# Eight images through four attention layers: steps moved between VectorE, ScalarE and GpSimd, and a new order of steps

**Trace summary.** How to read it: one execution, slowest core, us unless ns; L and a number is a source line. 1 busy time by engine, 2 the same in 40 slices (tenths; PEclk the granted TensorE clock), 3 DMA queues, 4 the chain that set the end, 5 groups by cost and what they waited for, 6 DMA issues and landing times.

```text
span 114.9 us, 3871 instructions
## 1 busy us (share of the span) xinstructions
PE 107.8 (94%) x1519; PEld 83.5 (73%) x1519; DVE 83.0 (72%) x200; ACT 75.6 (66%) x222; POOL 62.9 (55%) x117
## 2 busy tenths in 40 slices
PE   6899999999999979999999999999999899899990
PEld 4479888868886757779676669567666668699980
DVE  0187674666872487668958989989998998998622
ACT  0555497859918989483878598556777587387650
POOL 7952447297871236765303843189988804905800
PEclk9999999999999999999999999999999999999998
DMA  3990000000000000000332000452254332360352
GB/s 22 364 330 0 0 6 3 0 3 0 0 6 0 0 3 6 0 0 5 90 80 60 0 6 23 140 82 38 69 137 51 94 93 79 32 65 0 99 184 94
DMA packets 13473, 6.49 MB, mean 57 GB/s; under 512 B 9360, under 2 KB 12816, under 8 KB 13456
## 3 DMA queue, kind: packets, MB, share of 16 engines
q1 hardware_dynamic: 12336, 4.93, 17.8%
q10 hardware_dynamic: 1120, 1.33, 4.1%
HBM read 4.68 MB, written 1.57 MB: 54 GB/s over the span
## 4 chain that ended last, share of the span: by engine, by line
PE 70%; DVE 8%; POOL 7%; DMA 5%; ACT 4%; issue 2%; ACTq 1%
PE bank L773 9%; PE bank L828 9%; PE bank L865 7%; PE bank L792 6%; DMA x_all<-in_x_dram 5%; PE bank L812 5%; PE bank L879 4%; POOL prob L378 4%; PE bank L855 4%; PE bank L764 3%; PE bank L896 3%; PE bank L757 3%; PE bank L802 3%; PE bank L825 2%; DVE prob L668 2%
## 5 line engine op out<-in xcount | busy, mean ns | idle before, releaser
L378 POOL TENSOR_TENSOR prob<-prob,inv 128x512 f32<-128x512 f32 x16 | 16.8, 1075 | 9.3 <-DVE inv L678 9.2
L478 ACT ACTIVATE prob<-bank,negmax 128x256 f32<-128x256 f32 (+1 forms) x48 | 19.2, 412 | 1.9 <-POOL negmax L357 1.0
L828 PE MATMUL bank<-probT,v 128*128 128x256 f32 x64 | 17.2, 394 | 0.1
L773 PE MATMUL bank<-packed,xT 128*128 128x128 f32 (+1 forms) x96 | 15.0, 280 | 0.6 <-DVE xT L649 0.6
L773 PEld LDWEIGHTS bank<-packed,xT 128*128 128x128 f32 x96 | 13.1, 191 | 3.0 <-issue 2.6
L828 PEld LDWEIGHTS bank<-probT,v 128*128 128x128 f32 x64 | 10.9, 189 | 3.5 <-issue 1.4
L500 ACT ACTIVATE prob<-prob 128x512 f32<-128x512 f32 x16 | 9.8, 630 | 4.1 <-DVE prob L668 4.1
L485 ACT ACTIVATE probT<-bank 128x512 f32<-128x512 f32 x16 | 9.5, 596 | 4.2 <-PE bank L812 3.9
L504 ACT ACTIVATE probT<-bank 128x512 f32<-128x512 f32 x16 | 9.2, 594 | 3.8 <-PE bank L865 3.7
L666 DVE TENSOR_REDUCE negmax<-bank 128x8 f32<-128x512 f32 x16 | 10.9, 683 | 0.9 <-PE bank L855 0.8
L459 ACT ACTIVATE v<-bank 128x256 f32<-128x256 f32 (+1 forms) x24 | 8.9, 387 | 3.9 <-PE bank L773 3.9
(11 more groups left out here) (103 smaller groups left out, 224.0 us busy)
## 6 DMA issues: line engine op xcount, KB each, us to landing
kdiag<-k_rows SPq DMA_DIRECT2D x32, 64.0 KB, 2.2
out_dram<-x_all SPq DMA_DIRECT2D x8, 128.0 KB, 1.9
x_all<-in_x_dram SPq DMA_DIRECT2D x2, 256.0 KB, 4.3
x_all<-in_x_dram ACTq DMA_DIRECT2D x2, 256.0 KB, 5.2
vdiag<-v_rows SPq DMA_DIRECT2D x8, 64.0 KB, 3.0
packed<-in_pack_dram ACTq DMA_DIRECT2D x1, 384.5 KB, 5.7
k_rows<-kT SPq DMA_DIRECT2D x4, 64.0 KB, 1.6
v_rows<-vt SPq DMA_DIRECT2D x4, 64.0 KB, 1.8
```

What stands on the lines that cost most here:

```text
L378: nc.gpsimd.tensor_tensor(p, p, inv[g][:, h, :].unsqueeze(2).broadcast_to([128, HEADS, KEYS]), ALU.mult)\
L478: last = nc.scalar.activation(prob[g][:, t, 0:keys], psum(f"scores{layer}", g)[:, keys * t:keys * t + keys], ACT.Exp, bias=negmax[g][:, t, ...
L773: last = mm(ps[:, wide * t:wide * t + wide], xT[g][:, 128 * t:128 * t + 128], weights, start=True, stop=True)
L828: last = mm(ps[:, 0:TOK], vals[:, k, 0:C], probT[g][:, 0, TOK * k:TOK * k + TOK], start=k == 0, stop=k == TILES - 1)
```

**Timings so far.**

| what | before |
|---|---|
| median of 3 runs | 116.95 us (116.83 to 117.25) |
| the profiled execution | 116.91 us |
| its span in the profile | 114.9 us |
| TensorE (PE) busy | 107.8 us |
| VectorE (DVE) busy | 83.0 us |
| ScalarE (ACT) busy | 75.6 us |
| GpSimd (POOL) busy | 62.9 us |
| granted TensorE clock, mean | 0.997 |

**Reference program.**

```python
def reference(x, ...):                    # x: 8 images of 16 x 16 tokens, 128 channels, float32
    # layer 0: group norm (16 groups), then attention over all 256 tokens
    xn = (xg - mean) * rsqrt(var + EPS)   # mean and var over (H, W, 8 channels of the group)
    h = xn * gamma + beta
    x = h + softmax((h @ wq + bq) @ (h @ wk + bk).T * C ** -0.5) @ (h @ wv + bv)
    # layer 1: attention within each row of 16 tokens
    x = gamma1 * (softmax(relu(x @ Wq + bq) @ relu(x @ Wk + bk).T) @ (x @ Wv + bv)) + x
    # layer 2: attention over all 256 tokens, 16 query channels
    x = gamma2 * (softmax((x @ Wb) @ (x @ Wc).T) @ (x @ Wd)) + x
    # layer 3: 8 heads; keys and values from a 3 x 3 average pool with stride 2 (64 tokens)
    qt = (x @ w_q + b_q).reshape(BS * N_HEADS, H * W, -1)      # a plain reshape
    kt = (pool(x) @ w_k + b_k).reshape(BS * N_HEADS, H * W // 4, -1)
    vt = (pool(x) @ w_v + b_v).reshape(BS * N_HEADS, H * W // 4, -1)
    return (softmax(qt @ kt.T / 4) @ vt).reshape(BS, H, W, -1) @ w_o + b_o + x
```

**Change tried.**

- **The group norm.** The difference of two averaging matrices (`avg_less`) is made once; TensorE then puts out the deviations of the half means and the means themselves in five small matmuls in place of one, and adds the variances in two in place of one. VectorE copies and squares, in place of reducing, subtracting, squaring and adding. The shift becomes one instruction for each image, and an image's normalisation waits for its own.
- **The loads.** All four loads of the images are issued from SyncE, ahead of the weights, and the weights wait until the first images have landed; ScalarE issues only the first constants.
- **Shares.** `qk0` of images 0 to 2 goes to ScalarE; `q3` of images 0, 1, 4 and 6 to VectorE; the scaling of layer 0 for images 4, 6 and 7 to VectorE; that of layer 2 for images 0 to 5 to GpSimd; the clearing of the key buffers is dealt anew.
- **Layer 3, images 4 to 7.** GpSimd adds the two halves of each head's 64 exponentials (`halves3`), and VectorE sums 32 instead of 64.
- **New orders** for all five engines, with one zero matmul more ahead (33 for 32) and two more behind (9 for 7).

```diff
-warm:15 xT:0@0 warm:1 xT:2@1 mean:0@2 xT:4@3 warm:2 xT:6@1 var:0@3 fuse:0@2 warm:7 mean:2@2 warm:7 v0:0@1 var:2@0
...
-probT3a:5@3 x3:2@7 y3:2 probT3b:4@3 probT3b:5@2 x3:7@5 y3:3 x3:4@3 pv3:4@2 pv3:5@4 y3:4 probT3a:7@4 probT3b:7@1 x3:5@6
-x3:6@7 probT3a:6@3 y3:5 probT3b:6@0 pv3:7@3 pv3:6@0 y3:7 y3:6
...
+warm:15 xT:0@0 warm:1 xT:2@1 warm:2 mean:0@2 warm:2 xT:4@3 warm:1 var:0@1 warm:1 xT:6@4 warm:2 fuse:0@3 warm:6 mean:2@3 warm:3 qk0:0@4
+var:2@0 v0:0@1 qk0:1@2 v0:1@0 scores0:0@3 scores0:1@0 v0:2@1 qk0:3@2 qk0:5@4 qk0:4@5 scores0:3@2 v0:4@3 qk0:2@0 v0:3@5
...
+probT3b:0@2 probT3b:1@5 scores3:4@16 kv3:6@2 scores3:5@45 pv3:1@1 q3:6@0 probT3a:3@1 fill:6 probT3b:3@6 x3:0@1 q3:7@7
+probT3a:2@6 probT3b:2@2 pv3:3@7 pv3:0@5 fill:3 scores3:6@67 scores3:7@52 probT3a:4@0 y3:0 x3:6@6 probT3a:5@4 pv3:2@0
...
+x3:4@4 y3:3 probT3b:4@5 x3:1@7 x3:2@0 y3:1 x3:7@3 probT3b:5@2 x3:5@5 pv3:4@1 pv3:5@2 probT3a:6@1 y3:5 y3:4 y3:2
+probT3b:6@5 probT3a:7@1 probT3b:7@0 pv3:6@5 pv3:7@0 y3:6 y3:7
...
-o2:7 scores3a:2 o2:6 scores3b:2 sums3:3 sums3:2 kv3:4 kv3:6 scores3a:4 scores3b:4 scores3a:5 scores3b:5 sums3:4
-sums3:5 scores3a:7 scores3b:7 scores3a:6 scores3b:6 sums3:7 sums3:6 y3:0 y3:1 y3:2 y3:4 y3:3 y3:5 y3:7 y3:6
...
+max2:7 inv2:6 scale2:6 scores3a:3 inv2:7 scale2:7 scores3b:3 o2:6 scores3a:2 o2:7 scores3b:2 sums3:3 scores3a:4
+sums3:2 scores3b:4 kv3:4 scores3a:5 kv3:6 scores3b:5 q3:6 sums3:4 sums3:5 scores3a:6 scores3b:6 scores3a:7 scores3b:7
+y3:3 sums3:6 y3:0 y3:1 sums3:7 y3:5 y3:2 y3:4 y3:6 y3:7
...
-share3a:2 share3b:2 share3b:3 share3a:4 share3a:5 share3b:5 share3b:4 share3a:7 share3b:7 share3a:6 share3b:6
...
+pool:6 pool:7 share3a:3 share3b:3 share3a:2 share3b:2 halves3:4 halves3:5 share3a:4 share3a:5 share3b:4 share3b:5
+halves3:6 halves3:7 share3a:6 share3b:6 share3a:7 share3b:7
...
+        HALVES_ADDED = POOL_STEPS + 1
+        halved = {g for step, g, _ in steps_of(POOL_ORDER) if step == "halves3"}
+        halves = [probT[g][:, 0, :].rearrange("p (t c m) -> p t c m", t=TILES, c=HEADS) for g in range(IMAGES)]
...
-            for g in range(0, IMAGES, 4):
+            for g in range(0, IMAGES, 2):
                 sp.dma_start(x_all[:, g:g + 2], x_v[:, g:g + 2]).then_inc(s_x[g], 16)
-            sp.dma_start(packed[W0][:, :], packs[W0][0]).then_inc(s_packed[W0], 16)
+            sp.wait_ge(s_x[0], 16)
+            for n in (W0, W12, CONST_B, W3):
...
-            def scale_prob0(g):
-
-                pool.wait_ge(s_inv[g], INVERSE0)
+            def scale_prob(layer, g):
+
+                pool.wait_ge(s_inv[g], INVERSE0 if layer == 0 else INVERSE2)
                 p = prob[g][:, :, 0:TOK]
...
+            def add_halves(g):
+
+                pool.wait_ge(s_exp3[g], HALVES)
+                e = prob[g][:, :, :].rearrange("p t (c m) -> p t c m", c=HEADS)
+                nc.gpsimd.tensor_tensor(halves[g], e[:, :, :, 0:KEYS // 2], e[:, :, :, KEYS // 2:KEYS], ALU.add).then_inc(s_pool[g], 1)
...
-            for g in range(2, IMAGES, 4):
-                act.dma_start(x_all[:, g:g + 2], x_v[:, g:g + 2]).then_inc(s_x[g], 16)
-            act.dma_start(packed[W12][:, :], packs[W12][0]).then_inc(s_packed[W12], 16)
-            act.dma_start(packed[CONST_B][:, :], packs[CONST_B][0]).then_inc(s_packed[CONST_B], 16)
-            act.dma_start(packed[W3][:, :], packs[W3][0]).then_inc(s_packed[W3], 16)
...
-                act.wait_ge(s_factors, 2 * (NORM_INDEX[g] + 1))
+                act.wait_ge(s_factors, NORM_INDEX[g] + g + 2)
...
+                if step == "qk0":
+                    if step not in first:
+                        wait_drained(act, "fuse", 0)
+                    wait_filled(act, "qk0", g)
+                    nc.scalar.activation(qT[g][:, 0, :], psum("qk0", g)[:, 0:TOK], ACT.Identity, bias=fused[:, B_COL:B_COL + 1])\
...
-                link(nc.vector.tensor_reduce(out=means[:, at], in_=psum("mean", g)[:, 0:2 * NORM_SIZE[g]].rearrange(
-                    "p (g h) -> p g h", h=2), op=ALU.add, axis=AX.X))
-                link(nc.vector.tensor_tensor(spread[:, at, :], stats[:, at, :, 1],
-                                             means[:, at].unsqueeze(2).broadcast_to([128, NORM_SIZE[g], 2]), ALU.subtract))
-                link(nc.vector.tensor_tensor(spread[:, at, :], spread[:, at, :], spread[:, at, :], ALU.mult))
-                nc.vector.tensor_tensor(spread[:, at, :], spread[:, at, :], stats[:, at, :, 2], ALU.add)\
-                    .then_inc(*drained_by("mean", g))
+                off = view(psum("mean", g)[:, 0:2 * NORM_SIZE[g]], NORM_SIZE[g])
+                link(nc.vector.tensor_copy(spread[:, at, :], off))
+                nc.vector.tensor_tensor(spread[:, at, :], spread[:, at, :], off, ALU.mult).then_inc(s_spread, 1)
...
-                link(nc.vector.scalar_tensor_tensor(means[:, at], means[:, at], -1.0, part["gn_gamma"].broadcast_to([128, NORM_SIZE[g]]), ALU.mult, ALU.mult))
+                nc.vector.scalar_tensor_tensor(means[:, at], psum("mean", g)[:, MEAN_AT:MEAN_AT + NORM_SIZE[g]], -1.0,
+                                               part["gn_gamma"].broadcast_to([128, NORM_SIZE[g]]), ALU.mult, ALU.mult).then_inc(*drained_by("mean", g))
...
-                link(nc.vector.tensor_tensor(shift_gn[:, at], means[:, at], var_gn[:, at], ALU.mult))
-                nc.vector.tensor_tensor(shift_gn[:, at], shift_gn[:, at], part["gn_beta"].broadcast_to(wide), ALU.add).then_inc(s_factors, 1)
+                wait_drained(dve, "mean", g)
+                for i in range(g, g + NORM_SIZE[g]):
+                    nc.vector.scalar_tensor_tensor(shift_gn[:, i:i + 1], means[:, i:i + 1], var_gn[:, i:i + 1], part["gn_beta"],
+                                                   ALU.mult, ALU.add).then_inc(s_factors, 1)
+
+            def average_weights():
+
+                dve.wait_ge(s_packed[CONST_F], 16)
+                nc.vector.tensor_tensor(avg_less[:, :], group_avg, ident, ALU.subtract).then_inc(s_avg, 1)
...
-                dve.wait_ge(s_exp3[g], HALVES)
-                nc.vector.tensor_reduce(out=inv[g][:, :, :], in_=prob[g][:, :, :].rearrange("p t (c m) -> p t c m", c=HEADS),
-                                        op=ALU.add, axis=AX.X).then_inc(s_inv[g], 1)
+                if g in halved:
+                    dve.wait_ge(s_pool[g], HALVES_ADDED)
+                    addends = halves[g]
+                else:
+                    dve.wait_ge(s_exp3[g], HALVES)
+                    addends = prob[g][:, :, :].rearrange("p t (c m) -> p t c m", c=HEADS)
+                nc.vector.tensor_reduce(out=inv[g][:, :, :], in_=addends, op=ALU.add, axis=AX.X).then_inc(s_inv[g], 1)
...
+                if step == "q3":
+                    if step not in first:
+                        dve.wait_ge(s_bias, 2)
+                    wait_filled(dve, "q3", g)
+                    nc.vector.tensor_scalar(qT[g][:, 0, :], psum("q3", g)[:, 0:TOK], float(DH) ** -0.5, part["bq3"], ALU.mult, ALU.add)\
+                        .then_inc(*drained_by("q3", g))
...
-            def averages(tile, g, of):
-
-                mm(begin(pe, tile, g)[:, 0:2 * NORM_SIZE[g]], group_avg, of, start=True, stop=True).then_inc(*filled_by(tile, g))
+            def deviations_of_means(g):
+
+                n = NORM_SIZE[g]
+                ps, halves = begin(pe, "mean", g), stats[:, g:g + n, :, 1]
+                off = view(ps[:, 0:2 * n], n)
+                mm(off, avg_less[:, :], halves, start=True, stop=False, skip_group_check=True)
+                for h in range(2):
+                    mm(off[:, :, h], group_avg, halves[:, :, 1 - h], start=False, stop=True, skip_group_check=True)
+                for h in range(2):
+                    last = mm(ps[:, MEAN_AT:MEAN_AT + n], group_avg, halves[:, :, h], start=h == 0, stop=h == 1)
+                last.then_inc(*filled_by("mean", g))
+
+            def variances(g):
+
+                n = NORM_SIZE[g]
+                ps = view(begin(pe, "var", g)[:, 0:2 * n], n)
+                mm(ps, group_avg, stats[:, g:g + n, :, 2], start=True, stop=False)
+                mm(ps, group_avg, spread[:, g:g + n, :], start=False, stop=True).then_inc(*filled_by("var", g))
```

More of the change, by code:

```diff
@@ L27 @@
 DIRECT = 2
+MEAN_AT = 32
 IMAGES_AT_ONCE = 2
@@ L47 @@
-pv3:0@1 probT3a:1@0 q3:5@4 probT3b:1@7 kv3:6@5 scores3:4@06 pv3:1@7 scores3:5@15 probT3b:2@0 probT3a:2@7 q3:6@6 x3:3@0
-q3:7@2 fill:3 pv3:2@7 probT3a:3@2 probT3b:3@5 x3:0@1 x3:1@6 scores3:7@43 scores3:6@25 y3:0 pv3:3@4 probT3a:4@7 y3:1
-probT3a:5@3 x3:2@7 y3:2 probT3b:4@3 probT3b:5@2 x3:7@5 y3:3 x3:4@3 pv3:4@2 pv3:5@4 y3:4 probT3a:7@4 probT3b:7@1 x3:5@6
-x3:6@7 probT3a:6@3 y3:5 probT3b:6@0 pv3:7@3 pv3:6@0 y3:7 y3:6
+warm:15 xT:0@0 warm:1 xT:2@1 warm:2 mean:0@2 warm:2 xT:4@3 warm:1 var:0@1 warm:1 xT:6@4 warm:2 fuse:0@3 warm:6 mean:2@3 warm:3 qk0:0@4
@@ new lines @@
+var:2@0 v0:0@1 qk0:1@2 v0:1@0 scores0:0@3 scores0:1@0 v0:2@1 qk0:3@2 qk0:5@4 qk0:4@5 scores0:3@2 v0:4@3 qk0:2@0 v0:3@5
```

(96 more changed lines are left out.)

**Forecast.** The prediction took TensorE to bound the kernel. From 116.95 us it took 1.2 us for the start and 0.3 us for the middle and end, giving 115.45 us; it predicted 115.4 us, range 113.7 to 117.2.

**Effect.** The edit cost 3.9% of the run time.

The changed kernel takes 121.67 us (median of 4 runs, 121.42 to 121.90) against 116.91 us (116.83 to 117.25): a ratio of 1.039, 95% interval 1.036 to 1.042. It is slower by 4.8 us. The profiled execution took 121.90 us with a span of 119.9 us, 5.0 us more than before.

What follows compares the result with a forecast made beforehand.

Steps and rivals of the forecast that it cites:

- The start: Before real work is ready: the new order and loads were to make it 1.2 us earlier.
- the first variance matmul: In the start, at 8.05 us: it would no longer stand behind the last pair of images, turned only at 7.55.
- the VectorE instructions that were dropped: In the start: two of four linked VectorE steps and one in the shift go, the linked steps at about 0.2 us each.
- the added small matmuls: In the start: the extra small matmuls were to give some 0.3 us back.
- TensorE bounds the kernel: Whole kernel: TensorE is busy for 107.8 of 114.9 us, so other engines' work matters only where TensorE waits, and in the start.
- The middle and the end: Behind the start: 0.3 us saved net, after 0.3 us for the two zero matmuls added.
- each image's own chain: For four images, through GpSimd and VectorE: it grows by some 0.5 us, while new orders hide part of the waits.
- the strongest way to the slow side: Last images: two pairs each wait about 1 us for GpSimd; middle waits add another microsecond: 118.0 us; slower overall 0.15.
- the estimated 1.1: GpSimd's added addition for each of four images: about 1.1 us, from the 1.075 us of a like operation.
- The freed VectorE time: For four images: VectorE saves about half of 1.2 us each and is 2.4 us freer.
- the zero matmuls between 80 and 90 us: Stretch from 80 to 90 us: about a microsecond of zero matmuls beside about 0.8 us of idle TensorE.

Runs made afterwards that it cites:

- run 128: No label of a run: the verb in "value products there run 128 records in 0.8 us". Separately, the kernel before with its stream shifted by 128 records took 122.6 us.

**Why the prediction was wrong.**

It said 115.4 us, faster with a chance of 0.71. Measured were 121.67 us, slower by 4.8 us. The main cause is not one thing but three losses on TensorE's own line. The two largest are a later start, about 1.7 us, and two pauses in which TensorE waits for its own instructions, about 1.8 us.

**The start, forecast 1.2 us earlier, came 1.7 us later.** The first score product begins at 14.62 us, not 12.94. The prediction had the first variance matmul gain from no longer standing behind the last pair of images; it began at 8.32 us, not 8.05. The prediction counted the VectorE instructions that were dropped (about 0.2 us each) and put the added small matmuls at 0.3 us. In the trace the five for the first means take 1.3 us (6.42 to 7.71) where one took 0.4 us, and five more stand directly ahead of the first real product. Nor did I read the new order of VectorE: the moments of the last two images stand ahead of the first images' scale, which is made 0.96 us after GpSimd has its input ready. With the old group norm, VectorE's old order there and the first query product ahead of the second group's means, the rest as changed, the first real product began at 10.69 us, as before the change (10.78), and not at 12.39; its time, 122.7 us, did not fall, as its trace has a longer pause (2.3 us) and a lower clock later on. With the new loads, group norm and first orders alone in the old kernel, it took 119.2 us, 1.7 us more (ratio 1.015). In its trace a first score product that is 2.1 us late is followed by a first score step of layer 3 that is 2.4 us late: none of a late start is made good, as TensorE is busy nearly all the time behind it. That reading, that TensorE bounds the kernel, held.

**The middle and the end, forecast 0.3 us better, came about 3.3 us worse.** That is what is left of the 5.0 us of the span.
- Two pauses of TensorE, 1.5 and 1.4 us at 92 and 99 us, come from its instruction loads. The prediction took TensorE's work as a list of steps that can be moved freely. Each pause ends 2.5 or 2.4 us behind the beginning of a 16 KB load, at records 1985 and 2241 of its stream (a record is one weight load, matmul or semaphore instruction). The loads had begun only 0.9 and 0.8 us before those records were reached, and value products there run 128 records in 0.8 us. In the traces of all eleven kernels, 13 loads began less than 2 us ahead of the record that needed them (one of them 0.1 us behind it), and each of these places shows a pause, of 0.3 to 2.3 us; the other 111 began at least 2.4 us ahead, and none does. With the stream shifted by 80 records, the same steps had no such pause and took 8.86 us instead of 10.63 us: 1.8 us. The whole kernel took 133.7 us all the same, with a start 7.3 us later and other pauses near its end, so the 1.8 us are read from one stretch and are no measured time. The new orders are not needed for such a pause: the old orders with 128 records more took 122.6 us. In the trace of its slowest run, 124.4 us, one such pause and the lower clock behind it make 3.4 us, a slower start 1.7 us and mostly a wait for key transfers the rest. With 28 records fewer the old orders took 117.2 to 122.6 us, a scatter that is not explained, and with 24 more, forecast to be harmless, 116.9 us.
- The halves on GpSimd. The prediction had each image's own chain grow "by some 0.5 us", hidden by the orders, and named their lying bare as the strongest way to the slow side. Alone in the old kernel they cost 1.5 us (118.7 us, ratio 1.013), since GpSimd's two additions (1.28 us each, not the estimated 1.1) delay the scaling of the last pair by 1.7 us. Here that rival was right in mechanism. In the changed kernel itself less of it is seen: from the end of the last score matmuls to TensorE's end it takes 14.2 us against 13.7 us, so about 0.6 us. The chain is not all that differs there, so this is the traces' reading and not a measured share. The freed VectorE time (2.4 us over the span) was real, but no gain from it is seen.
- About 0.9 us is left (5.0 - 1.7 - 1.8 - 0.6). A wait of TensorE for VectorE's scaling of layer 2, 0.8 us at 81 us, is the largest piece in sight; no run isolates it.
- One reading was off without bearing on this: the zero matmuls between 80 and 90 us, put at about a microsecond, take 0.6 us from the first to the last.

**The chances.** The range's upper end, 117.2 us, was below even the rival's own 118.0 us. The fall to the slow side that the prediction named was one of three. What the range lacked was a term for a start that could be later and for idle time that no semaphore explains.

What stays open: a form of the changed kernel with no pause at all was not found, so its time is not known. Undoing its start in place changed nothing measurable in its time. What decides when a load begins is open as well; mostly it begins between 1 and 200 records behind the mark before its own, in one case 256 records behind it, when TensorE had already run out. What makes the last 0.9 us is open too.

**What to carry to other kernels.**

In a kernel that one engine bounds, number that engine's instructions, and look at what it runs between the beginning of each load of its instructions and the place that needs it: a dense run of tiny matmuls there can leave it with nothing to run. If a reordering comes out slower with "issue" time in the middle of a step, shift the stream by a few records ahead of everything else before you blame the order. Take matmuls of an ordinary width for it: 47 very small ones brought a start 7.3 us later, and 24 of 128 columns cost nothing.

Small matmuls are not free where a chain of single results waits for them, and a helper engine's average load says nothing about the last pair's chain: read which engine's queue the last images go through.

**What the runs showed of the hardware that was not expected.**

- TensorE stood still for up to 2.3 us waiting for its own instructions. Numbering by records, every such pause of these runs lies at a number that leaves 193 when divided by 256 (1985, 2241, 2497, 2753, 3009, 3265), right behind the matmul or the weight load there. All 13 ended 2.3 to 3.0 us after a 16 KB load had begun.
- With each of the seven pauses of 1.6 us and more, the granted clock fell for a while to its lower level, 1.2 GHz: over the 5 us from 100 us on, the mean was 0.66 with a pause of 2.3 us up to 100.3 us and 0.76 with one of 2.1 us up to 101.1 us. Behind the pauses of 1.4 and 1.5 us in the changed kernel the clock stayed at 1.00. So a long pause costs twice.
- With ten of the first zero matmuls (256 columns) replaced by 74 very small ones (16 columns), the four transposes of the second pair of images, at 5.7 us, took 1.06 us against 0.66 us in the kernel before.
